# Gate stage: engines work one more pair apart, rings of four, tail rows zeroed three pairs earlier

## The chip, the cores and the metric

The kernel runs on one core of a Trainium2 chip. Its engines (TensorE = PE, VectorE = DVE, ScalarE = ACT, GpSimd = POOL, SyncE = SP) each run their own list of instructions in order and meet at semaphores. The metric is the device time of one execution in microseconds; lower is better.

## What is computed

A graph layer with two convolutions over 6250 nodes, then a mixture of experts. The part that the change touches is the hinge between the two:

```python
x = x + gnn(layernorm(x))             # two graph convolutions, each with a batch norm
h = layernorm(x)                      # per row over 256 columns
gate_logits = h @ gate_w + gate_b     # 16 experts, two are chosen per row
...
x = x + ffn(h)                        # experts, weighted sum, layer norm, gamma, beta
```

The second batch norm (its scale and offset), `x + z`, the layer norm `h` and the gate logits are done in the gate stage.

## The kernel before

The 6250 rows are 49 tiles of 128 rows (P = 128). The program is a sequence of stages: edges and counts, first product, second product, batch norm, gate, routing, experts, combination. A stage is a block in which every engine has a list of its own, and all engines meet at its end.

The gate stage works on pairs of tiles: `NB` is 25, pair 24 has one tile only (of 106 valid rows). For a pair k:

- SP loads the transposed z into `zt` (`load_z`, L1213, four buffers) and the rows of x into `xin` (`load_x`, L1222, `RING` buffers);
- ScalarE applies the batch norm to z, giving `zn` (`normalize`, L1263, two instructions);
- PE transposes `zn` back to rows into PSUM (`back`, L1305, profile name z_back_ps);
- DVE adds x, giving `x1` (L1355; in the profile the tile is called x), and takes its statistics (L1369, L1382: `st`, `mv`);
- ScalarE takes the root (L1296), DVE the reciprocal (L1348) and the shift (L1359);
- DVE normalises the first tile (`xn`, L1363) and ScalarE the second (`spread`, L1273); SP stores both to `token_rows` (L1242);
- PE transposes `xn` (L1330), ScalarE copies it to SBUF (`copy`, L1280, `xnT`), PE multiplies by the gate weights (L1320), DVE adds the gate bias (L1375: `logits`);
- POOL adds beta to `x1` for the last stage (L1253).

At the stage's start ScalarE's queue also issues the load of the first expert weights (two transfers of 4 MB, L1285), which run beside the first pairs.

The order is written by hand, as each engine's loop over b. ScalarE's iteration b holds copy(b-2), normalize(b+2), spread(b-1), root(b). PE's holds back(b+2), the gate of pair b-2, the transposes of xn of pair b-1. DVE's holds the reciprocal of pair b-1, x1(b), shift and xn of pair b-1, statistics of b, logits of b-3. SP's loop is

```python
for b in range(NB):
    if b + 4 < NB:
        load_z(b + 4)
    if b + RING < NB:
        load_x(b + RING)
    sp.wait_ge(s_xn, b + 1)
    sp.wait_ge(s_xna, second(b + 1))
    sp.dma_start(row_tiles(m.rows, b)[:, :, 0:D], xn[b % RING][:, 0:tiles_of(b), :]).then_inc(s_kept[b % RING], 16)
```

where `s_xn` is raised by DVE's part of xn and `s_xna` by ScalarE's (`spread`). `load_z(b)` waits until the normalisation of pair b-4 is done; `load_x(b)` until x1 of pair b-RING is, and for the last pair also for `s_zero`: its tile has rows without data, which DVE sets to zero in its iteration 24 (L1343). `wait(engine, sem, value)` is a wait only where value is positive.

Of the kernel before, what the change touches and what calls it, by code (L numbers as in the profile page):

```python
# [335 lines left out]
def wait(engine, sem, value):  # L336

    if not isinstance(value, int) or value > 0:
        engine.wait_ge(sem, value)  # L339
# [37 lines left out]
def tiles_of(b):  # L377
    return min(2, NT - 2 * b)
# [798 lines left out]
def gate_stage(nc, m, x, gate_w, gate_b, beta, ew1):  # L1177
    RING = 3
    with ExitStack() as ctx:
        sem = m.sem  # L1180

        def sb(name, shape, n, dt=F32):
            return [ctx.enter_context(nc.sbuf_tensor(f"{name}{i}", shape, dt)) for i in range(n)]
# [3 lines left out]

        zt, zn = sb("zt_gate", [P, 2, 2, P], 4), sb("zn", [P, 2, 2, P], RING)
        xin, x1, xn, xnT = (sb(n, [P, 2, D], k) for n, k in (("x_gate", RING), ("x1_", RING), ("xn", RING), ("xnT", 2)))
# [18 lines left out]
        with nc.Block() as block:  # L1208
            @block.sync
            def _(sp):  # L1210
# [22 lines left out]
                load_z(3)  # L1233
                load_x(2)
                for b in range(NB):
                    if b + 4 < NB:
                        load_z(b + 4)
# [5 lines that stand above are left out]
# [14 lines left out]
            def _(act):  # L1257
                def normalize(b):
                    n = tiles_of(b)
                    act.wait_ge(s_zt[b % 4], 16 * (b // 4 + 1))  # L1260
                    wait(act, s_zb, b - RING + 1)
                    for c in range(2):
                        last = act.activation(zn[b % RING][:, 0:n, c, :], zt[b % 4][:, 0:n, c, :], ACT.Identity, bias=m.offset[:, c:c + 1],  # L1263
                                              scale=m.scale[:, c:c + 1])
                    last.then_inc(s_zn, 1)
# [18 lines left out]
                for k in range(2):  # L1284
                    act.dma_start(m.ew1[:, k, :, :], ew1[:, k * P:(k + 1) * P, :].rearrange("e p f -> p e f")).then_inc(m.s_weights, 16)  # L1285
                for b in range(NB + 2):
                    if b >= 2:
                        copy(b - 2)
                    if b + 2 < NB:
                        normalize(b + 2)  # L1290
                    if 1 <= b <= NB:
                        spread(b - 1)
                    if b < NB:
                        act.wait_ge(s_mv, b + 1)
                        wait(act, s_rstd, b - 1)
                        act.activation(root[b % 2][:], mv[b % RING][:, :, 1], ACT.Sqrt, bias=m.eps[:, 0:1]).then_inc(s_root, 1)  # L1296

            @block.tensor
            def _(pe):
                def back(b):  # L1300
                    pe.wait_ge(s_zn, b + 1)
                    wait(pe, s_x1, b - 1)
                    for t in range(tiles_of(b)):
                        for c in range(2):
                            last = pe.transpose(zps[b % 2][:, t * D + c * P:t * D + (c + 1) * P], zn[b % RING][:, t, c, :], m.ident[:])  # L1305
                    last.then_inc(s_zb, 1)
# [3 lines left out]
                pe.wait_ge(s_w, 32)  # L1310
                for b in range(NB + 2):
                    if b + 2 < NB:
                        back(b + 2)
                    if b >= 2:
                        a = b - 2
                        pe.wait_ge(s_xc, a + 1)
                        wait(pe, s_lg, a - 1)
                        for t in range(tiles_of(a)):
                            for c in range(2):
                                last = pe.matmul(gps[a % 2][:, t * GW:(t + 1) * GW], xnT[a % 2][:, t, c * P:(c + 1) * P], gw[:, c, :],  # L1320
                                                 start=(c == 0), stop=(c == 1))
                        last.then_inc(s_g, 1)
                    if 1 <= b <= NB:
                        a = b - 1
                        pe.wait_ge(s_xn, a + 1)
                        pe.wait_ge(s_xna, second(a + 1))
                        wait(pe, s_xc, a - 1)
                        for t in range(tiles_of(a)):
                            for c in range(2):
                                last = pe.transpose(xps[a % 2][:, t * D + c * P:t * D + (c + 1) * P], xn[a % RING][:, t, c * P:(c + 1) * P],  # L1330
                                                    m.ident[:])
                        last.then_inc(s_xt, 1)

            @block.vector
            def _(dve):
                for r in range(RING):
                    dve.memset(mv[r][:], 1.0)
                for b in range(NB + 3):
                    r, q, n = b % RING, b % 2, tiles_of(b)
                    a = b - 1  # L1340
                    if b == NB - 1:
                        dve.wait_ge(s_x1, NB - RING)
                        dve.memset(xin[r][96:P, 0, :], 0.0).then_inc(s_zero, 1)  # L1343
                    if 0 <= a < NB:
# [20 lines left out]
                    if b < NB:  # L1365
# [4 lines left out]
                        last.then_inc(s_st, 1)  # L1370
                    a = b - 3
                    if 0 <= a < NB:
# [614 lines left out]
```

## Time and profile before

| | us |
|---|---|
| median of 3 runs | 2334.76 (2332.41 to 2334.98) |
| span of the profiled execution | 2334.8 |
| gate stage: first load to last logits | 1567.0 to 1687.75 |
| its 14 steady pairs (10 to 24), per pair | 3.65 |

The span runs from the first to the last instruction of one execution; all times in the rows are microseconds from its start. An instruction's row gives its start and its duration; an "[idle before <-releaser]" says how long its engine had stood and what let it go on. "SPq" and "ACTq" rows are the issue of a DMA by that engine; a DMA lands some microseconds after its issue. PEclk is the share of TensorE's full clock that was granted.

### The profile page before, as it was taken

The page shows a single profiled execution, that of the slowest core. Times are in us where ns is not written, and L with a number is a line of the kernel's source. Part 1 is how long each engine was busy: PE and PEld are TensorE (multiplying, and loading weights), DVE is VectorE, ACT ScalarE, POOL GpSimd, SP SyncE. Part 2 cuts the span into 40 slices and gives each one's busy share as a digit, 9 for nine tenths or more (in the row PEclk, how much of TensorE's full clock was granted, in tenths as well). Part 3 has the DMA queues.
Part 4 walks back from the last instruction along what each step waited for, and adds up shares of the span by engine and source line. Part 5 has one row for each costly group of instructions (what it writes and reads, how often), then busy time and mean ns, then how long its engine had stood idle before and what let it go on. Part 6 is the DMA issues. An engine that isn't in the chain of part 4 may idle for free. (4 is left out here: it accounts for less than half of the span.)

```text
span 2334.8 us, 38181 instructions
## 1 busy us (share of the span) xinstructions
PE 2008.8 (86%) x11502; PEld 1553.6 (67%) x11502; DVE 1205.3 (52%) x2929; ACT 1076.2 (46%) x1754; POOL 479.4 (21%) x411
## 2 busy tenths in 40 slices
PE   1689999999999998799999999965527999999950
PEld 1467777777777776678888888854425666666630
DVE  6676777676777774622222222224473444444448
ACT  0357777777777775722223222214412333333324
POOL 5650000000000000000000000003323666666634
PEclk9989999999999999899999999987858999999985
DMA  3332111111111111422222222218583444444458
GB/s 97 82 126 85 64 62 64 55 59 62 64 64 50 64 62 67 128 94 88 85 80 80 80 80 83 86 50 293 166 204 106 65 64 66 66 66 64 65 112 254
DMA packets 135580, 213.39 MB, mean 91 GB/s; under 512 B 19551, under 2 KB 112093, under 8 KB 135349
## 3 DMA queue, kind: packets, MB, share of 16 engines
q1 hardware_dynamic: 105980, 160.25, 21.1%
q0 software_dynamic: 25056, 40.61, 9.9%
q10 hardware_dynamic: 4440, 11.31, 1.4%
q8 instruction: 46, 0.75, 0.1%
q14 instruction: 58, 0.47, 0.1%
HBM read 124.33 MB, written 94.22 MB: 94 GB/s over the span
## 5 line engine op out<-in xcount | busy, mean ns | idle before, releaser
L683 PE MATMUL sum_ps_b<-h,counts 128*128 128x512 f32 x2401 | 654.1, 408 | 0.0
L1166 PE MATMUL sum_ps_p<-h,wide 128*128 128x512 f32 x2401 | 559.2, 393 | 8.6 <-DVE wide L1100 8.6
L1166 PEld LDWEIGHTS sum_ps_p<-h,wide 128*128 128x128 f32 x2401 | 448.8, 189 | 100.9 <-DVE wide L1100 9.0
L683 PEld LDWEIGHTS sum_ps_b<-h,counts 128*128 128x128 f32 x2401 | 423.8, 189 | 71.9
L706 ACT ACTIVATE counts<-group_ps 128x784 fp32r<-128x784 f32 x392 | 323.9, 826 | 202.2 <-PE group_ps L674 202.1
L1248 POOL MEMSET gate_w_sb<- 128x256 f32 x1 | 0.3, 307 | 1405.2 <-POOLq L332 1405.2
L636 DVE TENSOR_TENSOR lo_onehot<-iota,loT 128x1024 bf16<-128x1024 f16 x392 | 267.5, 682 | 0.0
L674 PEld LDWEIGHTS group_ps<-key_onehot,lo_onehot 128*128 128x128 bf16 x3136 | 177.0, 116 | 101.0 <-issue 83.4
L674 PE MATMUL group_ps<-key_onehot,lo_onehot 128*128 128x98 bf16 x3136 | 227.6, 215 | 5.8 <-DVE lo_onehot L636 5.8
L1729 PEld LDWEIGHTS ye_ps<-ew,hidT 128*128 128x128 f32 x912 | 168.6, 190 | 78.5 <-issue 60.8
L630 DVE TENSOR_TENSOR key_onehot<-key_table,keyT 128x784 bf16<-128x784 f16 x392 | 218.0, 556 | 3.3 <-PE group_ps L674 2.3
L1717 PE MATMUL hid_ps<-ew,xeT 128*128 x456 | 218.1, 601 | 0.1
L1729 PE MATMUL ye_ps<-ew,hidT 128*128 x912 | 215.5, 379 | 1.4 <-DVE hidT L1772 1.4
L714 ACT ACTIVATE count_bytes<-counts 128x768 uint8<-128x768 f32 (+1 forms) x245 | 209.9, 858 | 0.0
L1688 POOL DMA_INDIRECT moe_sums<-ye,slot_target x114 | 182.0, 1596 | 132.7 <-DVE ye L1765 132.7
L540 DVE SCALAR_TENSOR_TENSOR z_p<-sum_ps_p,dis,low_p 128x256 f32<-128x256 f32 x49 | 23.7, 484 | 343.2 <-ACT low_p L534 343.2
L534 ACT ACTIVATE low_p<-sum_ps_p,dis 128x256 f32<-128x256 f32 x49 | 23.3, 475 | 341.4 <-PE sum_ps_p L1166 341.4
L1765 DVE SCALAR_TENSOR_TENSOR ye<-ye_ps,token_weight,ye 128x256 f32<-128x256 f32 x114 | 55.1, 483 | 239.2 <-PE ye_ps L1729 239.2
L1772 DVE TENSOR_SCALAR hidT<-hidT_ps,b_columns 128x128 f32<-128x128 f32 x456 | 128.4, 344 | 40.1 <-PE hidT_ps L1707 40.0
L1678 POOL DMA_INDIRECT xe<-token_rows,slot_source x114 | 112.5, 987 | 119.2 <-POOLq L332 60.3
L1741 ACT ACTIVATE xeT<-xe_ps 128x256 f32<-128x256 f32 x114 | 43.8, 384 | 166.6 <-PE xe_ps L1700 166.6
L1754 ACT ACTIVATE hid<-hid_ps 128x512 f32<-128x512 f32 x114 | 68.1, 597 | 113.3 <-PE hid_ps L1717 113.3
(244 smaller groups left out, 2063.1 us busy)
## 6 DMA issues: line engine op xcount, KB each, us to landing
counts<-count_bytes SPq DMA_DIRECT2D x49, 784.0 KB, 3.3
bytes_in<-counts SPq DMA_DIRECT2D x49, 784.0 KB, 4.4
y_parts<-moe_sums SPq DMA_DIRECT2D x48, 256.0 KB, 3.5
ew<-in_L_ffn_w ACTq DMA_DIRECT2D x2, 4096.0 KB, 30.2
ew<-in_L_ffn_w SPq DMA_DIRECT2D x4, 2048.0 KB, 17.6
moe_sums<-zero_row POOLq DMA_DIRECT2D x1, 6784.0 KB, 22.6
z_t<-zt_b SPq DMA_DIRECT2D x49, 128.0 KB, 1.7
zt_in<-z_t SPq DMA_DIRECT2D x49, 128.0 KB, 2.2
```

The lines of the kernel that those rows point to most:

```text
L630: dve.tensor_tensor(out[:], m.iota2[:].unsqueeze(1).to_broadcast([P, 4, KEYS, 2]), column.rearrange("p (g c) -> p g c", g=4).unsqueeze(2). ...
L636: dve.tensor_tensor(out[:], m.iota4[:].unsqueeze(1).to_broadcast([P, 2, P, 4]), column.rearrange("p (g c) -> p g c", g=2).unsqueeze(2).to_ ...
L674: last = pe.matmul(group_ps[q % RING][:, 4 * g + c, 0:KEYS], lo1[q % AHEAD][:, g, :, c], key1[q % AHEAD][:, 2 * g + c // 2, :, c % 2], sta ...
L683: last = pe.matmul(s.sum_ps[1 - r][:], counts[1 - r][:, h, :], m.h[:, h, :, :].rearrange("p a d -> p (a d)"), start=(h == 0), stop=(h == N ...
L706: act.activation(counts[r][:, :, q * 16:(q + 1) * 16].rearrange("p h (v d) -> p h v d", d=BD), group_ps[q % RING][:, :, 0:KEYS].rearrange( ...
L714: act.activation(bytes_[1 - r][:, first:end, :], counts[1 - r][:, first:end, :].bitcast(F32), ACT.Copy).then_inc(s_byte, 1)
L1166: last = pe.matmul(s.sum_ps[r][:], counts[r][:, h, :], m.h[:, h, :, :].rearrange("p a d -> p (a d)"), start=(h == 0), stop=(h == NT - 1))
L1678: pool.indirect_dma_start(out=xe[t % XE][:], out_offset=None, in_=m.rows, in_offset=bass.IndirectOffsetOnAxis(ap=m.source[:, t:t + 1], axi ...
L1688: pool.indirect_dma_start(out=m.acc, out_offset=bass.IndirectOffsetOnAxis(ap=m.target[:, a:a + 1], axis=0), in_=ye[a % YE][:], in_offset=N ...
L1717: last = pe.matmul(hps[a % 2][:], xT[a % 2][:, k, :], m.ew1[:, k, bass.ds(e, 1), :].rearrange("p o f -> p (o f)"), start=(k == 0), stop=(k ...
L1729: last = pe.matmul(yps[a % 2][:, 0:D], hT[:, k, :], m.ew2[k][:, bass.ds(e, 1), :].rearrange("p o f -> p (o f)"), start=(k == 0), stop=(k = ...
L1772: last = dve.tensor_scalar(hT[:, c, :], tps[a % 2][:, c * P:(c + 1) * P], m.b1t[:, bass.ds(e * 4 + c, 1)], 0.0, ALU.add, ALU.max)
```

## The change

`RING` is four instead of three, for x, x1, xn and mv; `zn` keeps three buffers and `zt` four. The first x loads become four. ScalarE's iteration b now holds normalize(b+2), root(b-1), spread(b-2), copy(b-3). PE's holds back(b+2), transposes of xn of pair b-2, gate of pair b-4. DVE's holds reciprocal, shift and xn of pair b-2 and logits of b-5. The tail rows of x are zeroed in DVE's iteration 21. SP's loop is the same text.

```diff
@@ -1175,7 +1175,7 @@
 
 
 def gate_stage(nc, m, x, gate_w, gate_b, beta, ew1):
-    RING = 3
+    RING = 4
     with ExitStack() as ctx:
         sem = m.sem
 
@@ -1185,7 +1185,7 @@
         def ps(name, n):
             return [ctx.enter_context(nc.psum_tensor(f"{name}{i}", [P, 512], F32)) for i in range(n)]
 
-        zt, zn = sb("zt_gate", [P, 2, 2, P], 4), sb("zn", [P, 2, 2, P], RING)
+        zt, zn = sb("zt_gate", [P, 2, 2, P], 4), sb("zn", [P, 2, 2, P], 3)
         xin, x1, xn, xnT = (sb(n, [P, 2, D], k) for n, k in (("x_gate", RING), ("x1_", RING), ("xn", RING), ("xnT", 2)))
         st, mv = sb("ln1_stats", [P, 2, 6], 2), sb("ln1_mv", [P, 2, 2], RING)
         root, rstd, back_by = sb("ln1_root", [P, 2], 2), sb("ln1_rstd", [P, 2], 2), sb("ln1_shift", [P, 1], 2)
@@ -1232,6 +1232,7 @@
                 sp.dma_start(gb[:], gate_b.rearrange("(a n) -> a n", a=1).to_broadcast([P, NE])).then_inc(s_w, 16)
                 load_z(3)
                 load_x(2)
+                load_x(3)
                 for b in range(NB):
                     if b + 4 < NB:
                         load_z(b + 4)
@@ -1258,9 +1259,9 @@
                 def normalize(b):
                     n = tiles_of(b)
                     act.wait_ge(s_zt[b % 4], 16 * (b // 4 + 1))
-                    wait(act, s_zb, b - RING + 1)
+                    wait(act, s_zb, b - 2)
                     for c in range(2):
-                        last = act.activation(zn[b % RING][:, 0:n, c, :], zt[b % 4][:, 0:n, c, :], ACT.Identity, bias=m.offset[:, c:c + 1],
+                        last = act.activation(zn[b % 3][:, 0:n, c, :], zt[b % 4][:, 0:n, c, :], ACT.Identity, bias=m.offset[:, c:c + 1],
                                               scale=m.scale[:, c:c + 1])
                     last.then_inc(s_zn, 1)
 
@@ -1283,17 +1284,18 @@
                 normalize(1)
                 for k in range(2):
                     act.dma_start(m.ew1[:, k, :, :], ew1[:, k * P:(k + 1) * P, :].rearrange("e p f -> p e f")).then_inc(m.s_weights, 16)
-                for b in range(NB + 2):
-                    if b >= 2:
-                        copy(b - 2)
+                for b in range(NB + 3):
                     if b + 2 < NB:
                         normalize(b + 2)
                     if 1 <= b <= NB:
-                        spread(b - 1)
-                    if b < NB:
-                        act.wait_ge(s_mv, b + 1)
-                        wait(act, s_rstd, b - 1)
-                        act.activation(root[b % 2][:], mv[b % RING][:, :, 1], ACT.Sqrt, bias=m.eps[:, 0:1]).then_inc(s_root, 1)
+                        c = b - 1
+                        act.wait_ge(s_mv, c + 1)
+                        wait(act, s_rstd, c - 1)
+                        act.activation(root[c % 2][:], mv[c % RING][:, :, 1], ACT.Sqrt, bias=m.eps[:, 0:1]).then_inc(s_root, 1)
+                    if 2 <= b <= NB + 1:
+                        spread(b - 2)
+                    if b >= 3:
+                        copy(b - 3)
 
             @block.tensor
             def _(pe):
@@ -1302,26 +1304,17 @@
                     wait(pe, s_x1, b - 1)
                     for t in range(tiles_of(b)):
                         for c in range(2):
-                            last = pe.transpose(zps[b % 2][:, t * D + c * P:t * D + (c + 1) * P], zn[b % RING][:, t, c, :], m.ident[:])
+                            last = pe.transpose(zps[b % 2][:, t * D + c * P:t * D + (c + 1) * P], zn[b % 3][:, t, c, :], m.ident[:])
                     last.then_inc(s_zb, 1)
 
                 back(0)
                 back(1)
                 pe.wait_ge(s_w, 32)
-                for b in range(NB + 2):
+                for b in range(NB + 4):
                     if b + 2 < NB:
                         back(b + 2)
-                    if b >= 2:
+                    if 2 <= b <= NB + 1:
                         a = b - 2
-                        pe.wait_ge(s_xc, a + 1)
-                        wait(pe, s_lg, a - 1)
-                        for t in range(tiles_of(a)):
-                            for c in range(2):
-                                last = pe.matmul(gps[a % 2][:, t * GW:(t + 1) * GW], xnT[a % 2][:, t, c * P:(c + 1) * P], gw[:, c, :],
-                                                 start=(c == 0), stop=(c == 1))
-                        last.then_inc(s_g, 1)
-                    if 1 <= b <= NB:
-                        a = b - 1
                         pe.wait_ge(s_xn, a + 1)
                         pe.wait_ge(s_xna, second(a + 1))
                         wait(pe, s_xc, a - 1)
@@ -1330,17 +1323,26 @@
                                 last = pe.transpose(xps[a % 2][:, t * D + c * P:t * D + (c + 1) * P], xn[a % RING][:, t, c * P:(c + 1) * P],
                                                     m.ident[:])
                         last.then_inc(s_xt, 1)
+                    if b >= 4:
+                        a = b - 4
+                        pe.wait_ge(s_xc, a + 1)
+                        wait(pe, s_lg, a - 1)
+                        for t in range(tiles_of(a)):
+                            for c in range(2):
+                                last = pe.matmul(gps[a % 2][:, t * GW:(t + 1) * GW], xnT[a % 2][:, t, c * P:(c + 1) * P], gw[:, c, :],
+                                                 start=(c == 0), stop=(c == 1))
+                        last.then_inc(s_g, 1)
 
             @block.vector
             def _(dve):
                 for r in range(RING):
                     dve.memset(mv[r][:], 1.0)
-                for b in range(NB + 3):
+                for b in range(NB + 5):
                     r, q, n = b % RING, b % 2, tiles_of(b)
-                    a = b - 1
-                    if b == NB - 1:
+                    a = b - 2
+                    if b == NB - RING:
                         dve.wait_ge(s_x1, NB - RING)
-                        dve.memset(xin[r][96:P, 0, :], 0.0).then_inc(s_zero, 1)
+                        dve.memset(xin[(NB - 1) % RING][96:P, 0, :], 0.0).then_inc(s_zero, 1)
                     if 0 <= a < NB:
                         dve.wait_ge(s_root, a + 1)
                         wait(dve, s_xn, a - 1)
@@ -1368,7 +1370,7 @@
                         for t in range(n):
                             last = dve.bn_stats(st[q][:, t, :], x1[r][:, t, :])
                         last.then_inc(s_st, 1)
-                    a = b - 3
+                    a = b - 5
                     if 0 <= a < NB:
                         n3 = tiles_of(a)
                         dve.wait_ge(s_g, a + 1)
```

ScalarE, at the start of its steady order (zn is the normalisation of z, ln1_root the root, xn its half of the layer norm, xnT the copy; the digits are buffer numbers). Before:

```order
L1296 ACTIVATE ln1_root1<-ln1_mv1,eps 128x2
L1280 ACTIVATE xnT0<-xn_t_ps0 128x512
L1263 ACTIVATE zn1<-zt_gate0,bn_offset,bn_scale 128x2x128 x2
L1273 ACTIVATE xn1<-x1_1,ln1_shift1,ln1_rstd1 128x256
L1296 ACTIVATE ln1_root0<-ln1_mv2,eps 128x2
L1280 ACTIVATE xnT1<-xn_t_ps1 128x512
L1263 ACTIVATE zn2<-zt_gate1,bn_offset,bn_scale 128x2x128 x2
L1273 ACTIVATE xn2<-x1_2,ln1_shift0,ln1_rstd0 128x256
L1296 ACTIVATE ln1_root1<-ln1_mv0,eps 128x2
L1280 ACTIVATE xnT0<-xn_t_ps0 128x512
L1263 ACTIVATE zn0<-zt_gate2,bn_offset,bn_scale 128x2x128 x2
```

After, the same place:

```order
L1274 ACTIVATE xn0<-x1_0,ln1_shift0,ln1_rstd0 128x256
L1264 ACTIVATE zn2<-zt_gate1,bn_offset,bn_scale 128x2x128 x2
L1294 ACTIVATE ln1_root0<-ln1_mv2,eps 128x2
L1274 ACTIVATE xn1<-x1_1,ln1_shift1,ln1_rstd1 128x256
L1281 ACTIVATE xnT0<-xn_t_ps0 128x512
L1264 ACTIVATE zn0<-zt_gate2,bn_offset,bn_scale 128x2x128 x2
L1294 ACTIVATE ln1_root1<-ln1_mv3,eps 128x2
L1274 ACTIVATE xn2<-x1_2,ln1_shift0,ln1_rstd0 128x256
L1281 ACTIVATE xnT1<-xn_t_ps1 128x512
L1264 ACTIVATE zn1<-zt_gate3,bn_offset,bn_scale 128x2x128 x2
L1294 ACTIVATE ln1_root0<-ln1_mv0,eps 128x2
```

The copy has moved from the head of an iteration to its end, and xn stands after the root and one iteration later: before, xn1 stands between the normalisation of zt_gate0 (pair 4) and that of zt_gate1 (pair 5), with that of zt_gate2 (pair 6) two places further; now xn1 stands behind the normalisation of zt_gate1 (pair 5), with only a copy between it and that of zt_gate2.

SP, the loads and stores after the first pairs. Before:

```order
L1222 DMA x_gate2<-in_x 128x2x256
L1213 DMA zt_gate0<-z_t 128x2x256
L1222 DMA x_gate0<-in_x 128x2x256
L1242 DMA token_rows<-xn0 128x2x256
L1213 DMA zt_gate1<-z_t 128x2x256
L1222 DMA x_gate1<-in_x 128x2x256
L1242 DMA token_rows<-xn1 128x2x256
L1213 DMA zt_gate2<-z_t 128x2x256
```

After:

```order
L1222 DMA x_gate2<-in_x 128x2x256
L1222 DMA x_gate3<-in_x 128x2x256
L1213 DMA zt_gate0<-z_t 128x2x256
L1222 DMA x_gate0<-in_x 128x2x256
L1243 DMA token_rows<-xn0 128x2x256
L1213 DMA zt_gate1<-z_t 128x2x256
L1222 DMA x_gate1<-in_x 128x2x256
L1243 DMA token_rows<-xn1 128x2x256
L1213 DMA zt_gate2<-z_t 128x2x256
```

One more load of x (x_gate3) stands ahead of that of zt_gate0; the loads and stores alternate as before, each load of zt_gate right behind the store of the pair five before it.

DVE, at the end of the stage. Before, from the zeroing on:

```order
L1375 TENSOR_TENSOR logits<-gate_ps0,gate_b_sb 128x32
L1382 BN_AGGR ln1_mv2<-ln1_stats1 128x2 x2
L1343 MEMSET x_gate0 32x256
L1348 RECIPROCAL ln1_rstd1<-ln1_root1 128x2
L1355 TENSOR_TENSOR x1_0<-z_back_ps0,x_gate0 128x256
L1359 SCALAR_TENSOR_TENSOR ln1_shift1<-ln1_mv2,ln1_rstd1 128x1
L1363 TENSOR_SCALAR xn2<-x1_2,ln1_mv2,ln1_rstd1 128x256
L1369 BN_STATS ln1_stats0<-x1_0 128x6
```

After:

```order
L1384 BN_AGGR ln1_mv0<-ln1_stats0 128x2 x2
L1345 MEMSET x_gate0 32x256
L1350 RECIPROCAL ln1_rstd1<-ln1_root1 128x2
L1357 TENSOR_TENSOR x1_1<-z_back_ps1,x_gate1 128x512
L1361 SCALAR_TENSOR_TENSOR ln1_shift1<-ln1_mv3,ln1_rstd1 128x1
L1365 TENSOR_SCALAR xn3<-x1_3,ln1_mv3,ln1_rstd1 128x256
L1371 BN_STATS ln1_stats1<-x1_1 128x6 x2
```

The zeroing has moved from just ahead of the last pair's sum (x1_0 of 256 columns, the second row below it) to ahead of the sum of pair 21.

## Rows read from the trace of the kernel before

**Rows 1.** Table by stretch: busy us and count per engine, clock, DMA share, GB/s
```profile
core 0: us, PE busy (x) PEld busy (x) DVE busy (x) ACT busy (x) POOL busy (x), PEclk, DMA share, GB/s
1567.00:1619.60 52.60, 23.83 (x116) 20.32 (x116) 19.02 (x75) 19.68 (x43) 12.51 (x10) 0.61 0.90 303
1619.60:1670.70 51.10, 27.82 (x224) 24.54 (x224) 30.68 (x127) 31.52 (x72) 20.04 (x15) 1.00 0.76 214
1670.70:1687.75 17.05, 9.32 (x52) 7.59 (x52) 5.49 (x27) 5.40 (x13) 2.88 (x3) 0.78 0.18 62
1576.00:1580.00 4.00, 0.00 (x0) 0.00 (x0) 0.00 (x0) 0.49 (x1) 0.83 (x1) 0.50 1.06 387
```

**Rows 2.** Timeline, steady part: start, us, engine, line, instruction [idle before <-releaser]
```profile
1634.20 1.08 ACT L1263 ACTIVATE zn<-zt_gate,bn_offset,bn_scale 128x256 f32<-128x256 f32 x2
...
1635.18 0.59 ACT L1273 ACTIVATE xn<-x,ln_shift,ln_rstd 128x256 f32<-128x256 f32 x1
...
1635.67 0.28 ACT L1296 ACTIVATE ln_root<-ln_mv,eps 128x2 f32<-128x2 f32 x1
...
1635.82 1.06 PE L1320 MATMUL gate_ps<-gate_w_sb,xnT 128*128 128x128 f32 x8
1635.84 0.37 SPq L1242 DMA_DIRECT2D token_rows<-xn  x1
...
1636.25 0.47 SPq L1213 DMA_DIRECT2D zt_gate<-z_t  x1
...
1636.72 0.60 PE L1330 MATMUL xn_t_ps<-ident,xn 128*128 128x128 f32 x4
...
1637.35 0.60 ACT L1280 ACTIVATE xnT<-xn_t_ps 128x512 f32<-128x512 f32 x1 [1.40 <-PE xn_t_ps L1330]
1637.85 1.08 ACT L1263 ACTIVATE zn<-zt_gate,bn_offset,bn_scale 128x256 f32<-128x256 f32 x2
```

**Rows 3.** Loads into zt_gate from 1610 to 1670, with time from issue to landing
```profile
L1213 SPq DMA_DIRECT2D zt_gate<-z_t x15: 467/469/1042, 1612.7 to 1665.5; - x15
...
DMA to landing us min/median/max: 3.3/3.8/3.8
```

**Rows 4.** Timeline while the expert weights load
```profile
1582.86 0.47 SPq L1213 DMA_DIRECT2D zt_gate<-z_t  x1
...
1585.16 1.09 ACT L1263 ACTIVATE zn<-zt_gate,bn_offset,bn_scale 128x256 f32<-128x256 f32 x2 [0.63 <-DMA zt_gate<-z_t]
...
1592.72 1.09 ACT L1263 ACTIVATE zn<-zt_gate,bn_offset,bn_scale 128x256 f32<-128x256 f32 x2 [2.10 <-DMA zt_gate<-z_t]
...
1598.95 1.09 ACT L1263 ACTIVATE zn<-zt_gate,bn_offset,bn_scale 128x256 f32<-128x256 f32 x2 [0.79 <-DMA zt_gate<-z_t]
```

**Rows 5.** Loads into zt_gate over the whole stage, issue to landing
```profile
DMA to landing us min/median/max: 3.0/3.8/9.8
```

**Rows 6.** The load into zt_gate issued at 1607.33
```profile
DMA to landing us min/median/max: 4.5/4.5/4.5
```

**Rows 7.** DMA issues of the stage: the expert weights, KB each, us to landing
```profile
ew<-in_L_ffn_w ACTq DMA_DIRECT2D x2, 4096.0 KB, 30.2
```

**Rows 8.** Timeline of the stage's end
```profile
1670.70 0.87 ACT L1263 ACTIVATE zn<-zt_gate,bn_offset,bn_scale 128x128 f32<-128x128 f32 x2
...
1674.96 0.30 SPq L1220 DMA_DIRECT2D x_gate<-in_x  x1
...
1680.35 0.42 DVE L1355 TENSOR_TENSOR x<-z_back_ps,x_gate 128x256 f32<-128x256 f32 x1 [5.27 <-DMA x_gate<-in_x]
...
1681.58 1.08 PE L1330 MATMUL xn_t_ps<-ident,xn 128*128 128x128 f32 x4 [4.06 <-DVE xn L1363]
...
1683.35 2.07 PE L1320 MATMUL gate_ps<-gate_w_sb,xnT 128*128 128x128 f32 x8 [0.69 <-ACT xnT L1280]
...
1685.21 0.63 PE L1330 MATMUL xn_t_ps<-ident,xn 128*128 128x128 f32 x2
...
1687.58 0.17 DVE L1375 TENSOR_TENSOR logits<-gate_ps,gate_b_sb 128x16 f32<-128x16 f32 x1 [1.93 <-PE gate_ps L1320]
```

## The prediction

> **What bounds the kernel now.** One core runs its stages one after the other, so a change in one stage moves the end by what that stage gains or loses, unless a neighbour overlaps it. The profiled execution's span is 2334.8 us, the median of the three timed runs 2334.76 us: the two can be used as one, and sums made in the trace are added to 2334.8. A pair is two row tiles (256 rows); the gate stage has 25, numbered 0 to 24; N(k) below is the normalisation of pair k from z (ScalarE, `zn<-zt_gate`), S(k) is ScalarE's half of its second normalisation (`xn<-x`), z(k) and x(k) are its loads, rows(k) its store.
>
> I read first the table by stretch [rows 1]. The stage is 120.6 us long, from its first load at 1567.0 to the last logits at 1687.75. No engine is near full in it: over the 14 pairs from N(10) at 1619.60 to N(24) at 1670.70 the period is 51.1 / 14 = 3.65 us, of which PE works 27.82 / 14 = 1.99, DVE 30.68 / 14 = 2.19, ScalarE 31.52 / 14 = 2.25 and POOL 1.43; DMA moves 214 GB/s there, against 387 GB/s while the expert weights load. The period must therefore be a loop through several engines.
>
> The timeline of one pair shows the loop [rows 2]. ScalarE normalises at 1634.20; PE transposes the result back, multiplies the gate (1635.82), then transposes xn (1636.72); only then can ScalarE copy (1637.35), after 1.40 us idle, and normalise the next pair (1637.85). Copy, normalisation, and PE's three steps make 3.65 us. That is the loop which the change takes apart.
>
> The same rows show a second loop, with slack. SP does its work strictly in order: load z(b+4), load x, wait for S(b), store rows(b), next b. So z(k+5) is issued only after S(k): S ends at 1635.18 + 0.59 = 1635.77, the store is issued at 1635.84 and the load of z(16) at 1636.25, that is 0.48 us after S(11) ended. It lands 3.8 us later [rows 3], at 1640.05, and N(16) needs it one period after N(15), at 1637.85 + 3.65 = 1641.50. It is 1.45 us early, because S(11) and N(16) are two of ScalarE's iterations apart. The same loop already binds where transfers are slow: under the weight load N(4), N(5) and N(6) stand 7.56 and 6.23 us apart, and N(5) starts 9.86 us after z(5) was issued [rows 4].
>
> **The change part by part.** (1) *Lag of S.* In the new order ScalarE's iteration b holds N(b+2), root(b-1), S(b-2), copy(b-3). S(k) sits in iteration k+2, N(k+5) in iteration k+3, at its very head. SP's program is the same: z(k+5) is still queued behind the wait for S(k) and behind rows(k). zt keeps four buffers and the loads keep their place, so ring four does nothing for them. The distance from S(k) to N(k+5) shrinks from two iterations to one, and the only work left in between is one copy (0.60). So ScalarE's own queue stops at N(k+5), with the root, S and copy behind it; and behind S stands SP with the next store and the next z. The period of that loop, by the rows: S's end to the issue of z 0.48 [rows 2], landing 3.8 [rows 3], a wake of about 0.05, N 0.98 until the next instruction (1635.18 - 1634.20), root about 0.22 (0.28 less the overlap of some 0.06 to 0.10 that neighbours on ScalarE show), S 0.59. Sum 6.1 us, against 3.65. In the kernel before, the same loop spans two iterations and asks for no more than 6.1 / 2 = 3.05 us of each; that is why it is hidden under 3.65.
>
> The landing time is the term that decides. From below: 3.0 us is the shortest in the stage [rows 5], which gives 5.3. From above: 4.5 was seen for z(9), just after the weights [rows 6]; that gives 6.8. I take 3.8, since z in the new loop goes out as now, 0.41 us after the store of rows and 0.5 before x. The Trainium skill (DMA: Bandwidth & Descriptors, Anatomy of one DMA) gives a fixed 2.0 us plus bytes over 436 GB/s, measured on GpSimd's path: 0.262 MB would land in 2.6 us and the period be 4.9. The row says 3.8, and decides; by the page's figure the sum would be some 22 us lower than mine.
>
> (2) *The old loop goes.* PE now transposes xn(b-2) ahead of the gate of pair b-4, and copy(b-3) needs a transpose of the iteration before. Worth up to 3.65 - 2.25 = 1.40 us a pair if ScalarE became the bound, but the z loop of (1) is late next, so worth nothing in the loop. PE would have 2 x 1.99 = 4.0 us of work a pair at the half clock, which still fits into 6.1.
>
> (3) *Start.* The weights are issued at the same place of ScalarE's queue in both, ahead of N(2). One more x load stands ahead of z(4). While the weights load, SP's queue gets about 387 - 8.39 MB / 30.2 us = 387 - 278 = 110 GB/s [rows 1, 7], so 0.262 MB costs it 2.4 us: N(4) starts about 1587.5 in place of 1585.16. S(0) now follows N(4), not N(3): it ends at 1589.3, and z(5) is issued at 1589.8, where it was 1582.86. It then has only rows(0) ahead: both take 2 x 2.4, and the rest of a landing is 3.8 less the 1.4 that the two take at 387 GB/s, so 7.2 us in all (bounds 3.8 and the 9.8 of z(5) now). N(5) at 1597.0, the end of S(1) 1.8 later, z(6) out at 1599.3. The weights end about 1600, since less else is moved, so z(6) lands in some 4.6 us and N(6) starts at 1603.9. Now it is 1598.95: the start costs 5.0 us (2 to 9).
>
> (4) *The 18 periods.* From N(6) to N(24) are 18 periods: 18 x 6.1 = 109.8 us, before 1670.70 - 1598.95 = 71.75. Costs 38.1 (by the bounds of landing, 23.6 to 50.7).
>
> (5) *Tail.* Now the zeroing of x(24) comes on DVE just ahead of its pair, so its load is issued only at 1674.96 and DVE stands 5.27 us until 1680.35 [rows 8]. In the new code the zeroing stands ahead of x1 of pair 21 and the load goes out with z(24): this wait goes. But the pipeline is deeper: at N(24) seven gates (18 to 24) and five transposes are open, where five gates were. PE sets the drain: 1.7 us until S frees the first transpose, then 4.5 transposes and 6.5 gates (pair 24 has one tile). At the full clock these take 0.60 and 1.06 each [rows 2], 9.6 in all; at the half one 1.08 and from start to next start 1.86 (1685.21 - 1683.35) [rows 8], 17.0. So 11.3 to 18.7; I take 15, against 1687.75 - 1670.70 = 17.05 now: 2 gained (5.8 gained to 1.7 lost). PE works a smaller share of the new loop, and at the wide spacing of the weight load the granted clock was 0.61 on average [rows 1]; inside the new loop nothing waits for PE's speed.
>
> (6) *Rest.* One more memset of a few bytes, ring indices, the four-deep rings of x1 and xn: no instruction more on a path. x1, xn and POOL get one more buffer, which no wait in the rows needs. The routing stage that follows starts when this one ends, and the weights are in long before either way.
>
> Sum: 5.0 + 38.1 - 2.0 = +41.1. Forecast **2334.8 + 41 = 2376 us**.
>
> **The rivals.** *A, faster.* The old loop goes and no load is late: the period falls from 3.65 to about the 2.25 of ScalarE, say 2.5, in the 18 periods: 71.75 - 45 = 27 less, the tail 5 less: about 2305 us. What speaks for it: no engine and not the DMA (214 of 387 GB/s) is full. Against: it needs z to land in under 2.5 - 2.3 = 0.2 us; even for no change the landing would have to be 3.65 - 2.3 = 1.35 us, less than half of the shortest in the stage. It holds only if SP's issue of z were not behind S, and the order of SP says it is.
> *B, slower by less.* With queues emptier in a longer period, z lands like the quickest of the stage, in 3.0 us: period 5.3, 95.4 - 71.75 = 23.6, start 2, tail -5: 2355 us. For it: the DMA would move only 0.79 MB a period, 130 to 150 GB/s. Against: over the 15 loads of the steady stretch, at 214 GB/s, landing was 3.3 to 3.8 with the median at the top [rows 3], so it seems set by the store ahead and the transfer itself, and both stay. The page's formula in (1) points this way too.
> *C, slower by more.* Landing stays high for more of the loop (z(6) and z(7) take the 9.8 us of z(5) too, some 5 more each), and the drain runs at the half clock (4 more): 2376 + 14 = 2390 and up to 2400.
> *D, no change.* The landing would be just the 1.35 us at which the new loop is as long as the old.
> The Trainium skill (DMA: Bandwidth & Descriptors, Rules for kernel authors) says to issue a DMA early and to wait for it late. This change leaves the issue where it was and brings the wait one iteration nearer to it.
>
> **How the numbers follow.** A measurement of this kernel can tell about 0.2% (5 us) from no change. Forecast with its own spread (landing 3.3 to 4.2, so 5.6 to 6.5 a period, start and tail between their bounds), 2359 to 2391: 0.80. B: 0.09. C: 0.07. A: 0.03. D: 0.01. The range is 2359 to 2391, which leaves out B, C, A and D, together 0.20. Faster 0.03, same 0.01, slower 0.96.
>
> **What would show it.** In the new profile: N's start to start in the middle at 6.1 us, with ScalarE idle 6.1 - 2.25 = 3.8 us in each ahead of `zn`, released by the DMA of zt_gate, where 1.40 us ahead of `xnT` released by PE stood. Landing of zt_gate at 3.8. SP waiting for ScalarE's `xn`, as now. No wait for x_gate in the tail, and the drain after N(24) 12 to 18 us. Stage some 160 us. If the wait ahead of `zn` is absent, step (1) is wrong and A has it; if it is there but shorter, the landing was mis-sized (B); if N(6) is later than 1608, the start was (C).

## The result, and the profile after

The changed kernel takes 2365.66 us (median of 4 runs, 2364.19 to 2367.05) against 2334.87 us (4 runs): a ratio of 1.0127, 95% interval 1.0115 to 1.0139. That is 30.8 us slower, where 41 were forecast. (The ratios in this document are those on record for all runs of the two kernels side by side; the quotient of the two medians here is 1.0132, inside the interval.) The profiled executions agree: spans of 2365.2 and 2334.8 us, 30.4 apart.

The same table by stretch as [rows 1], cut at the new kernel's own N(6), N(24) and last logits:

```profile
core 0: us, PE busy (x) PEld busy (x) DVE busy (x) ACT busy (x) POOL busy (x), PEclk, DMA share, GB/s
1569.45:1606.87 37.42, 8.23 (x32) 5.93 (x32) 9.80 (x38) 8.46 (x19) 7.08 (x6) 0.50 0.98 341
1606.87:1708.73 101.86, 59.63 (x288) 53.35 (x288) 41.02 (x163) 40.46 (x90) 25.83 (x18) 0.66 0.46 136
1708.73:1720.48 11.75, 10.22 (x72) 9.66 (x72) 5.91 (x27) 7.04 (x16) 2.33 (x2) 0.85 0.32 110
```

The stage is now 151.03 us long, before 120.7: these 30.3 us are all of the loss. Its middle moves 136 GB/s, where the kernel before moved 214 in its steady part, and ScalarE works 40.46 of 101.86 us. Nothing is full; the stage waits.

One period of the timeline, which answers to [rows 2]:

```profile
1640.73 1.09 ACT L1264 ACTIVATE zn<-zt_gate,bn_offset,bn_scale 128x256 f32<-128x256 f32 x2 [3.31 <-DMA zt_gate<-z_t]
1641.72 0.28 ACT L1294 ACTIVATE ln_root<-ln_mv,eps 128x2 f32<-128x2 f32 x1
...
1641.91 0.59 ACT L1274 ACTIVATE xn<-x,ln_shift,ln_rstd 128x256 f32<-128x256 f32 x1
...
1642.40 0.57 ACT L1281 ACTIVATE xnT<-xn_t_ps 128x512 f32<-128x512 f32 x1
...
1642.57 0.37 SPq L1243 DMA_DIRECT2D token_rows<-xn  x1
...
1642.98 0.47 SPq L1213 DMA_DIRECT2D zt_gate<-z_t  x1
...
1643.49 0.50 SPq L1222 DMA_DIRECT2D x_gate<-in_x  x1
1643.63 1.91 PE L1332 MATMUL gate_ps<-gate_w_sb,xnT 128*128 128x128 f32 x8
...
1646.17 1.09 ACT L1264 ACTIVATE zn<-zt_gate,bn_offset,bn_scale 128x256 f32<-128x256 f32 x2 [3.19 <-DMA zt_gate<-z_t]
```

ScalarE stands 3.19 and 3.31 us ahead of `zn`, released by a DMA; the 1.40 us ahead of `xnT` is gone. S ends at 1641.91 + 0.59 = 1642.50, the store goes out 0.07 us later, the load of z 0.48 us after S's end, and 3.19 us after that issue N starts. N, root and S take 1642.50 - 1640.73 = 1.77. The sum, 1.77 + 0.48 + 3.19 = 5.44, is the distance to the next N. The waits between N(6) and N(24) (us in total, times, longest):

```profile
ACT zn L1264 <- DMA zt_gate<-z_t: 62.8, 18, 4.6
...
DVE logits L1377 <- PE gate_ps L1332: 22.3, 18, 1.6
```

Eighteen waits for eighteen pairs, 62.8 us in all. DVE's waits for the gate are no part of this loop, since no load of z waits for the logits. SP's own waits over the stage, in the same columns, after and before:

```profile
SPq L1242 <- ACT xn L1274: 104.3, 24, 13.8
SPq L1241 <- ACT xn L1273: 69.2, 22, 7.9
```

SP spends 104.3 us of the stage waiting for ScalarE's half of xn, with the next load of z behind that wait. It waited there before too, 69.2 us, where the load still came early enough in the steady part; so this wait alone does not tell that the loop is closed, the wait of ScalarE ahead of `zn` does.

The start answers to [rows 4]. N(4), z(5), N(5), z(6), N(6):

```profile
1589.91 1.09 ACT L1264 ACTIVATE zn<-zt_gate,bn_offset,bn_scale 128x256 f32<-128x256 f32 x2 [5.30 <-DMA zt_gate<-z_t]
...
1592.17 0.47 SPq L1213 DMA_DIRECT2D zt_gate<-z_t  x1
...
1600.45 1.09 ACT L1264 ACTIVATE zn<-zt_gate,bn_offset,bn_scale 128x256 f32<-128x256 f32 x2 [8.77 <-DMA zt_gate<-z_t]
...
1602.71 0.47 SPq L1213 DMA_DIRECT2D zt_gate<-z_t  x1
...
1606.87 1.09 ACT L1264 ACTIVATE zn<-zt_gate,bn_offset,bn_scale 128x256 f32<-128x256 f32 x2 [4.17 <-DMA zt_gate<-z_t]
```

And the end, to [rows 8]: a late N, the last N, the sum of pair 23 (which waits for no x), the last logits:

```profile
1694.66 1.87 SPq L1222 DMA_DIRECT2D x_gate<-in_x  x1
...
1698.43 1.09 ACT L1264 ACTIVATE zn<-zt_gate,bn_offset,bn_scale 128x256 f32<-128x256 f32 x2 [4.29 <-DMA zt_gate<-z_t]
...
1708.73 0.88 ACT L1264 ACTIVATE zn<-zt_gate,bn_offset,bn_scale 128x128 f32<-128x128 f32 x2 [2.74 <-DMA zt_gate<-z_t]
...
1710.39 0.69 DVE L1357 TENSOR_TENSOR x<-z_back_ps,x_gate 128x512 f32<-128x512 f32 x1 [0.39 <-ACT xn L1274]
...
1718.97 0.19 DVE L1377 TENSOR_TENSOR logits<-gate_ps,gate_b_sb 128x32 f32<-128x32 f32 x1 [0.92 <-PE gate_ps L1332]
...
1720.31 0.17 DVE L1377 TENSOR_TENSOR logits<-gate_ps,gate_b_sb 128x16 f32<-128x16 f32 x1 [0.26 <-PE gate_ps L1332]
```

### The profile page after: what moved, and what is told of

It is laid out like the page before. It is cut to its first block and busy times, and to the rows that moved or that the text cites. A ratio compares the mean times of both kernels' runs of the same rounds, so it can differ in the third digit from the quotient of the medians.

```text
span 2365.2 us, 38179 instructions
## 1 busy us (share of the span) xinstructions
PE 2028.1 (86%) x11502; PEld 1571.7 (66%) x11502; DVE 1207.0 (51%) x2930; ACT 1074.7 (45%) x1754; POOL 478.8 (20%) x411
```

## The experiments

All are edits of the gate stage alone. The period is (N(24) - N(6)) / 18 of the profiled execution; "steady" is from N(10) to N(24); the gap, where a text gives one, is from the issue of z(k) to N(k), mean of pairs 7 to 24 unless said otherwise, in kernels where N waits for it. Each ratio is against runs of the kernel before that were made beside it (their medians lie between 2334.87 and 2337.24 us), not against the first row.

| kernel | median us | ratio to before (95%) | period | steady |
|---|---|---|---|---|
| before | 2334.87 | 1 | 3.99 | 3.65 |
| changed | 2365.66 | 1.0127 (1.0115 to 1.0139) | 5.66 | 5.65 |
| changed, store two pairs late | 2304.81 | 0.9872 (0.9857 to 0.9887) | 2.93 | 2.40 |
| changed, zt of six | 2306.99 | 0.9879 (0.9864 to 0.9894) | 3.18 | 2.61 |
| changed, zt of five | 2319.86 | 0.9928 (0.9911 to 0.9944) | 3.26 | 3.11 |
| changed, z issued ahead of the store | 2355.18 | 1.0080 (1.0063 to 1.0097) | 4.91 | 4.93 |
| changed, small x | 2365.05 | 1.0125 (1.0108 to 1.0142) | 5.54 | 5.61 |
| changed, lag of S undone | 2317.48 | 0.9916 (0.9900 to 0.9933) | 3.15 | 3.00 |
| before, gate lag alone | 2323.32 | 0.9946 (0.9929 to 0.9962) | 3.22 | 2.99 |
| before, zeroing ahead alone | 2329.05 | 0.9973 (0.9963 to 0.9982) | 3.88 | 3.65 |
| before, rings of four and zeroing | 2329.88 | 0.9977 (0.9968 to 0.9987) | 3.98 | 3.65 |
| changed, late store and zt of six | 2302.29 | 0.9854 (0.9838 to 0.9871) | 2.87 | 2.21 |

### The store two pairs late

```diff
-                for b in range(NB):
+                for b in range(NB + 2):
...
-                    sp.wait_ge(s_xn, b + 1)
-                    sp.wait_ge(s_xna, second(b + 1))
-                    sp.dma_start(row_tiles(m.rows, b)[:, :, 0:D], ...
+                    if b >= 2:
+                        a = b - 2
+                        sp.wait_ge(s_xn, a + 1)
+                        sp.wait_ge(s_xna, second(a + 1))
+                        sp.dma_start(row_tiles(m.rows, a)[:, :, 0:D], ...
```

> The changed kernel, but SP stores the rows of pair b-2 instead of pair b in its iteration b, so that no load of z stands behind the wait for ScalarE's half of xn of the newest pair. Theory (the lag's cost is the load of z queued behind that wait): the idle of ScalarE ahead of zn goes, the period falls from 5.7 to between 2.3 and 2.9 us, N(24) moves 50 us forward: about 2305 to 2315 us, faster than the kernel before. Rival 1 (the new order of PE or DVE is slow in itself): the period stays above 5 and the time at 2360 or more. Rival 2 (the DMA queue is the bound at this rate): period 3.6 or more, 2335 or more.

2304.81 us, 61 less than the changed kernel. Every engine's order but SP's is that of the change, so the order of PE, DVE and ScalarE is not slow in itself. The timeline of two neighbouring N shows the same work with nothing to wait for:

```profile
1632.21 1.09 ACT L1266 ACTIVATE zn<-zt_gate,bn_offset,bn_scale 128x256 f32<-128x256 f32 x2
...
1632.29 0.47 SPq L1213 DMA_DIRECT2D zt_gate<-z_t  x1
...
1634.37 1.08 ACT L1266 ACTIVATE zn<-zt_gate,bn_offset,bn_scale 128x256 f32<-128x256 f32 x2
```

2.16 us from N to N, which is ScalarE's own work. The mean of the steady part is 2.40; ScalarE still stands some 3 us in it for z, which now and then is late again.

### Six and five buffers for zt

```diff
-        zt, zn = sb("zt_gate", [P, 2, 2, P], 4), sb("zn", [P, 2, 2, P], 3)
+        zt, zn = sb("zt_gate", [P, 2, 2, P], 6), sb("zn", [P, 2, 2, P], 3)
...
-                    if b + 4 < NB:
-                        load_z(b + 4)
+                    if b + 6 < NB:
+                        load_z(b + 6)
```

(with the semaphores and indices of zt counted by six, and z(4) and z(5) loaded ahead of the loop; five likewise, with z(b+5) and z(4)).

> The changed kernel with SP's order kept, but six buffers for zt and the load of z of pair b+6 in SP's iteration b (z of pairs 4 and 5 ahead of the loop). Theory: the load still waits for S(b-1), but is needed three of ScalarE's iterations later, so its landing is hidden: the same 2305 to 2315 us as with the late store, within 5 us. Rival (it is the wait in SP's queue itself, however early the load, that costs): 2355 or more.

2306.99 us. SP still waits for S ahead of each load of z, but the load is needed two iterations later. The late store and the early load are two different edits with the same effect, and what they have in common is the distance in ScalarE's iterations from the wait to the N that needs the load. Between 1610 and 1650 what is left is mostly x:

```profile
DVE x L1359 <- DMA x_gate<-in_x: 6.4, 8, 2.8
...
ACT zn L1266 <- DMA zt_gate<-z_t: 2.7, 2, 1.9
```

> The changed kernel with five buffers for zt and the load of z of pair b+5 in SP's iteration b (z of pair 4 ahead of the loop): the load gets two of ScalarE's iterations instead of one. Theory: the loop is 1.77 + 0.48 + 3.3 = 5.55 us over two iterations, so 2.8 us a pair, between the changed kernel (5.66) and six buffers (5.55 / 3 = 1.85, under ScalarE's 2.2 us of work): 7 to 10 us more than with six buffers, 2313 to 2318 us. Rival (any slack is enough, the time is set by the start and the engines): as with six buffers, 2305 to 2310.

2319.86 us, 2 us above the expected range. The period is what the loop says once the gap is taken from this run: from N(10) on z took 4.0 us on average, and (1.77 + 0.48 + 4.0) / 2 = 3.13, measured 3.11. The 3.3 of the expectation was the gap of a quieter stage; the table by stretch of this run, N(9) to N(24), has 251 GB/s where the changed kernel has 136:

```profile
1613.55:1659.89 46.34, 32.19 (x238) 26.20 (x237) 33.28 (x134) 33.66 (x76) 20.73 (x15) 1.00 0.86 251
```

So the distances of one, two and three iterations give 5.65, 3.11 and 2.61 us a pair. The first two are the loop; the third would be about 2.1 by the loop (6.25 / 3) and is held by other waits, of which those for x above are the largest on DVE.

### z ahead of the store

```diff
+                load_z(4)
+                load_x(4)
                 for b in range(NB):
-                    if b + 4 < NB:
-                        load_z(b + 4)
-                    if b + RING < NB:
-                        load_x(b + RING)
                     sp.wait_ge(s_xn, b + 1)
                     sp.wait_ge(s_xna, second(b + 1))
+                    if b + 5 < NB:
+                        load_z(b + 5)
                     sp.dma_start(row_tiles(m.rows, b)[:, :, 0:D], ...
+                    if b + 5 < NB:
+                        load_x(b + 5)
```

> The changed kernel with SP issuing, after the same wait for xn of pair b, the load of z(b+5) first, then the store of pair b, then x(b+5). Theory (the loop is S's end, issue, landing, N, root, S): the issue moves from 0.48 to 0.07 us after S's end, so 0.41 us a pair less, 18 periods: 7.4, about 2358 us. If in addition the 0.26 MB of the store ahead of z in the queue make a part of the landing (0.7 us at 387 GB/s), z lands in 2.7 to 2.8 instead of 3.4 us and the time is 2345 to 2349. Rival (it is the wait for the store's data, not the load behind it, that sets the pace): unchanged, 2363 to 2367.

2355.18 us, between the two sums of the theory. Its timeline, one N, S, the three issues of SP and the next N:

```profile
1640.71 1.09 ACT L1266 ACTIVATE zn<-zt_gate,bn_offset,bn_scale 128x256 f32<-128x256 f32 x2 [2.50 <-DMA zt_gate<-z_t]
...
1641.90 0.59 ACT L1276 ACTIVATE xn<-x,ln_shift,ln_rstd 128x256 f32<-128x256 f32 x1
...
1642.55 0.37 SPq L1213 DMA_DIRECT2D zt_gate<-z_t  x1
1642.55 0.57 PEld L1325 LDWEIGHTS xn_t_ps<-ident,xn 128*128 128x128 f32 x4 [0.28 <-issue]
...
1642.96 0.48 SPq L1243 DMA_DIRECT2D token_rows<-xn  x1
...
1643.48 2.05 SPq L1222 DMA_DIRECT2D x_gate<-in_x  x1
...
1646.81 1.09 ACT L1266 ACTIVATE zn<-zt_gate,bn_offset,bn_scale 128x256 f32<-128x256 f32 x2 [3.84 <-DMA zt_gate<-z_t]
```

z goes out 0.06 us after S's end (1641.90 + 0.59), in place of 0.48. The mean gap is 3.08, in place of 3.41. Both parts are there: 0.41 + 0.33 = 0.74 us a period, and the period fell by 5.66 - 4.91 = 0.75. So the store ahead of z made at most about a third of a microsecond of the gap, half of what its bytes take at 387 GB/s. Up to 0.1 of it may be SP's own issue, which takes 0.37 us right behind a wait and 0.47 behind the store; the runs do not part the two.

### Small loads of x

```diff
-                        sp.dma_start(xin[r][:], row_tiles(x, b)).then_inc(s_x[r], 16)
+                        sp.dma_start(xin[r][0:16, 0, :], row_tiles(x, b)[0:16, 0, :]).then_inc(s_x[r], 16) if b >= 8 else ...
```

> The changed kernel with the loads of x of pairs 8 to 23 cut to 16 rows of the first tile (x of the other rows is left out, so the sums there use rows of an older pair). Theory (landing of z is set by its own transfer and the store just ahead of it): periods stay at about 5.6 us and the time within 3 us of the changed kernel, 2363 to 2368. Rival (x in flight beside it lengthens it, by up to the 0.5 us by which z landed later in the kernel before): 17 x 0.3 to 0.5, 2357 to 2361.

2365.05 us, the time of the changed kernel, and outside what the rival said. The mean gap was 3.29 against 3.41, which is worth 2 us and can't be told from none here. The x beside z makes at most about 0.1 us of z's landing in this kernel.

### Parts of the change alone

The gate lag, in the kernel before:

```diff
-                    if b >= 2:
-                        copy(b - 2)
                     if b + 2 < NB:
                         normalize(b + 2)
...
+                    if b >= 2:
+                        copy(b - 2)
...
-                    if b >= 2:
-                        a = b - 2
-                        pe.wait_ge(s_xc, a + 1)
...
                         last.then_inc(s_xt, 1)
+                    if b >= 3:
+                        a = b - 3
+                        pe.wait_ge(s_xc, a + 1)
```

> The kernel before with one part of the change alone: PE transposes xn ahead of the gate, which lags one more pair (b-3), ScalarE's copy(b-2) stands at the end of its iteration, DVE's logits lag four pairs; S, root and xn keep their lag, rings stay at three, the zeroing stays late. Theory: the copy loop of 3.65 us opens, the z loop keeps its two iterations and gives (0.5 + 3.3 + 1.6) / 2 = 2.7 us a pair, so 18 x 0.9 = 16 us less than before: about 2319 us (2315 to 2324). Rival (the copy loop is not what held the period): 2333 to 2336.

2323.32 us, inside the expected 2315 to 2324. The copy loop was indeed the bound of the kernel before, and behind it stood the z loop at two iterations: from N(10) on the gap is 3.9, and (1.6 + 0.5 + 3.9) / 2 = 3.0, measured 2.99. Its end still has the wait of the kernel before, at the sum of pair 24:

```profile
1668.62 0.42 DVE L1355 TENSOR_TENSOR x<-z_back_ps,x_gate 128x256 f32<-128x256 f32 x1 [5.31 <-DMA x_gate<-in_x]
```

The zeroing, in the kernel before:

```diff
-                    if b == NB - 1:
+                    if b == NB - RING:
                         dve.wait_ge(s_x1, NB - RING)
-                        dve.memset(xin[r][96:P, 0, :], 0.0).then_inc(s_zero, 1)
+                        dve.memset(xin[(NB - 1) % RING][96:P, 0, :], 0.0).then_inc(s_zero, 1)
```

> The kernel before with only the zeroing of x's tail rows moved ahead, from DVE's iteration 24 to 22 (three buffers). Theory: DVE's wait of 5.27 us for the last x goes and nothing takes its place: about 2329.5 us, 5 us less than before. Rival (another wait stands right behind it): within 1.5 us of before.

2329.05 us. From N(24) to the last logits 10.71 us, in place of 17.05. The rings beside it:

```diff
-    RING = 3
+    RING = 4
...
                 load_x(2)
+                load_x(3)
...
+                    if b == NB - RING:
```

> The kernel before with the rings of four, the fourth x load ahead of the loop and the zeroing three pairs ahead, but with every engine's order as before. Theory: the rings are worth nothing, since no wait of the steady part was for a buffer of x, x1 or xn: as with the zeroing alone, about 2329.5 us, perhaps 1 to 2 us more from the x load that stands ahead of z(4) under the weight load. Rival (the fourth load costs at the start, as the prediction had it): 2331 to 2334.

2329.88 us, under what the rival said. The two can't be told apart by their times, and the steady period is 3.65 in both and in the kernel before: in this order the rings gain nothing. N(4) stands 20.3 us after the stage's start, where it stood at 18.1 in the kernel before and at 18.9 with the zeroing alone: the fourth load of x ahead of z(4) costs 1.4 to 2.2 us there (2.4 were forecast). Whether the changed order, in which x1 and xn are held one pair longer, could do with rings of three was not run.

Then everything but the lag of S, which is the gate-lag diff and the rings diff together:

> The change with only the lag of S, root and xn undone (these as before), so with rings of four, the zeroing ahead, PE's transposes ahead of its gate, the gate, copy and logits lagging. Theory: the gains of the gate lag alone (about 13 us) and of the zeroing (about 6 us) add, since one is in the steady part and one in the tail: 2335 - 19 = 2316 us (2313 to 2320). Rival (with a tail that no longer waits for x, the drain of the longer gate pipeline eats the second gain): 2321 to 2324.

2317.48 us. The two gains add. The tail is 11.30 us. So all parts but one make the kernel 0.84% faster, and with the last part, S one pair later (and copy, gate and logits one more pair behind it), it is 1.27% slower: 48 us between them, of which the period holds 18 x (5.66 - 3.15) = 45.

### Both cures

The late store and the six buffers in one kernel.

> Both cures in the changed kernel: the store of rows two pairs late and six buffers for zt. Theory: with the late store alone ScalarE still waits for z where the store of another pair or the DMA engines are late (26.6 us ahead of zn, most under the weight load); with both only the DMA is left: 2298 to 2305 us. Rival (the DMA engines' rate sets the first ten pairs whatever the order): as with the late store, 2303 to 2308.

2302.29 us, the fastest of all, 1.46% under the kernel before and 2.7% under the changed one. The rival is right about the first ten pairs: N(10) stands 45.3 us after the stage's start, with the late store alone 47.8, and the DMA engines move 361 GB/s from 1572 to 1605 (363 with the late store alone). Steady period 2.21, with ScalarE at 27.26 of 28 us in this stretch and the DMA engines full:

```profile
1612.00:1640.00 28.00, 26.54 (x197) 23.53 (x198) 27.09 (x116) 27.26 (x63) 17.29 (x13) 0.94 1.08 357
```

## Why the prediction was right, and where a size was off

The sign, the place and the mechanism came as forecast. The size is off by a quarter: 2365.66 lies in the stated 2359 to 2391, but 10.3 us under the forecast, and is about as near to the 2355 of rival B. Term by term, in the profiled executions:

| term | forecast | measured |
|---|---|---|
| start, to N(6) | +5.0 | 37.42 - 31.93 = +5.5 |
| 18 periods | 109.8 - 71.75 = +38.1 | 101.86 - 71.75 = +30.1 |
| tail, after N(24) | 15 - 17.05 = -2.0 | 11.75 - 17.05 = -5.3 |
| sum | +41.1 | +30.3 |

Of the 10.8 us between the sums 8.0 are the periods and 3.3 the tail; the start is 0.5 the other way.

(1) *Lag of S.* The loop is there with each of its parts: 0.48 from S's end to z's issue as said, N to S's end 1.77 (1.79 in the sum). Two cures that share only the distance remove it, and undoing this lag alone does too. What was mis-sized is the landing: 3.8 and 0.05 for the wake, where the gap measured 3.41 on average (2.74 to 4.64). 18 x 0.44 = 7.9 us, all of the 8.0 between the two entries of the second line. The 3.8 was the median of [rows 3]. The same view over 1610 to 1630, 1630 to 1650 and 1650 to 1670:

```profile
DMA to landing us min/median/max: 3.3/3.3/3.3
DMA to landing us min/median/max: 3.8/3.8/3.8
DMA to landing us min/median/max: 3.8/3.8/3.8
```

Shortest, median and longest are the same in each: the view has a landing for only three of the 15 loads of its first line, and the forecast took it as firm ("set by the store ahead and the transfer itself"). The store ahead is at most 0.33 of it, and x beside it made next to no difference in the changed kernel. The three are also from a stretch that moves 214 GB/s, while the new loop moves 136, as rival B had reckoned (130 to 150); the gaps of the other kernels are longer where more moves (the last section), but why these were 3.8 stays open. Rival B had the right direction with 3.0; the measured gap lies between it and the forecast.

The formula of the Trainium skill (DMA: Bandwidth & Descriptors, Anatomy of one DMA) gave an estimate of 2.6 us for z. With no store just ahead of it in SP's queue the gap was 3.08 on average here, and in most pairs 2.8 to 3.1 (2.13 for z(24), which has half the size); the wake in it is small, since z(12) of the changed kernel lands after 3.3 us and N(12) starts after 3.31. So on this queue the trace is some 0.2 to 0.5 us above the estimate, and at 3.41 by 0.8 where a store stands ahead.

(2) *The old loop.* Gone as said and worth nothing in the change. Rival A's condition, that no load of z stands right behind S, did not hold; the kernel with the late store meets it and takes 2304.81 us, where A said about 2305. That they agree is in part luck. A's own terms, 27 and 5, add up to 2303. In the profiled execution of the late store the periods gave 19.0 (2.93 each and not 2.5), the tail 6.3, the start 3.2, which A had at nothing, and the stages behind the gate stage were 3.6 us shorter.

(3) *Start.* Right to 0.5 us, with two errors of which one takes back part of the other. N(4) came 2.3 us later than before, counted from the stage's start, as said. z(5) took 8.28 and not 7.2; z(6) 4.16 and not 4.6.

(5) *Tail.* The wait for x went, and a drain of 11.75 us was left, near the lower bound of 11.3 and not the 15 taken. What was mis-sized is the clock: the half one was weighed too heavily. The row of the drain shows 0.85 granted on average, after 0.66 in the loop, and PE busy 10.22 of the 11.75 us. The same table cut finer, and two gates of the drain:

```profile
1711.00:1713.00 2.00, 2.00 (x12) 2.00 (x11) 1.13 (x5) 0.60 (x1) 1.44 (x1) 0.50 0.54 184
1714.00:1718.00 4.00, 3.90 (x36) 3.73 (x35) 2.68 (x14) 2.61 (x7) 0.89 (x1) 1.00 0.38 133
```

```profile
1711.27 1.91 PE L1332 MATMUL gate_ps<-gate_w_sb,xnT 128*128 128x128 f32 x8
...
1716.76 1.06 PE L1332 MATMUL gate_ps<-gate_w_sb,xnT 128*128 128x128 f32 x8
```

PE ran at the half clock (1.2 GHz) there from 1711 to 1713, after it had stood 2.53 us until 1709.66 for N(24), and at the full one (2.4 GHz) from 1714 on, after it had worked without a break since 1710.39.

(6) *Rest.* In the order of the kernel before the rings are worth nothing, as the kernel with them and the zeroing shows. The length of 120.6 us given for the stage is 120.7 by the prediction's own rows; nothing hangs on it.

## What to carry to other kernels

Where an engine works one step further behind, look at what other queues wait for it: here SP's next load stood behind the store of what was delayed, and a loop that had 1.45 us of slack over two iterations became the bound at one. The period of such a loop is its whole length divided by the iterations it spans, so an iteration taken away costs far more than the slack suggests, and one buffer more for the load gives it back (2319.86 us, with the lag undone 2317.48); a second one, or the store moved two pairs later, gives more. A landing time on which a forecast rests should be read where an engine waits for it, and from a stretch that moves about as much as the forecast loop will; and ask how many landings a median stands for.

## What the runs showed of the hardware

- z's gap is not steady even in a quiet queue. In the changed kernel it is mostly 2.9 to 3.5, but pairs 8, 15 and 22 took 4.64, 4.31 and 4.28. Just behind the issue of z(22) SP's issue of x took 1.87 us in place of 0.50 (the row at 1694.66 above), behind that of z(15) 1.86, but behind that of z(8) 0.49. In the kernel with z ahead of the store a long issue stands at 1643.48 (2.05 us), in the gap of 4.26 of the next N. What makes the issue long, and whether it is what makes the gap long, is open.
- The same load took longer in stretches where more moves: a mean of 3.41 us at 136 GB/s, 4.0 at 251 GB/s (zt of five), and 3.9 and 4.0 at 261 and 254 GB/s (gate lag alone, lag of S undone; all three from N(10) on). The expectation for five buffers missed by this. That the traffic is the cause is not shown: with small loads of x the stretch moves 99 GB/s, and the gap was still 3.29.
- With enough distance the stage draws 357 GB/s with ScalarE full at the same time, close to the 387 GB/s of [rows 1], where the weights load beside z and x.
